# Two layer norms of a Mamba and attention block: means on column tiles, spreads on row tiles, 1/std by log and exp

**Profile.** One profiled execution on the slowest core, in us unless ns is written; L12 is line 12 of the kernel. 1 busy time (PEld: TensorE's weight loads), 2 busy tenths in 40 slices (PEclk: granted clock), 3 DMA queues, 4 the chain that ended last, 5 costly groups with the idle time before them and its releaser, 6 DMA issues. The chain is left out here.

```text
span 2634.2 us, 26813 instructions
## 1 busy us (share of the span) xinstructions
PE 2348.7 (89%) x9474; PEld 1014.0 (38%) x9474; DVE 1706.3 (65%) x1330; ACT 1057.0 (40%) x1203; POOL 1286.8 (49%) x546
## 2 busy tenths in 40 slices
PE   7987899878998789987768889999988899999998
PEld 3432343322433224332222245454431355555554
DVE  4799999999989999999995635554543411111111
ACT  3445554454544545445432434454432221111211
POOL 0689999999999999999982000000001200000000
PEclk9988999999999999999996699999995899999999
DMA  3211112211122111221112142322413021010110
GB/s 96 47 33 41 32 41 50 56 41 32 41 50 56 41 33 41 48 57 40 32 33 61 48 95 49 88 64 56 95 26 100 2 61 48 25 48 24 38 33 12
DMA packets 43314, 126.06 MB, mean 48 GB/s; under 512 B 11240, under 2 KB 12200, under 8 KB 42792
## 3 DMA queue, kind: packets, MB, share of 16 engines
q1 hardware_dynamic: 43176, 124.32, 19.1%
HBM read 32.99 MB, written 9.50 MB: 16 GB/s over the span
## 5 line engine op out<-in xcount | busy, mean ns | idle before, releaser
L704 POOL TENSOR_TENSOR hc<-hst,bc 128x1024 f32<-128x1024 f32 x384 | 908.6, 2386 | 114.4 <-DVE hst L641 108.4
L641 DVE TENSOR_TENSOR_SCAN hst<-pda,dbu 128x1024 f32<-128x1024 f32 x384 | 875.3, 2280 | 7.7 <-DVE dbu L632 7.5
L495 ACT ACTIVATE pda<-pda,a_neg 128x1024 f32<-128x1024 f32 x384 | 416.1, 1086 | 436.9 <-PE pda L328 433.7
L632 DVE TENSOR_TENSOR dbu<-pdtu,bc 128x1024 f32<-128x1024 f32 x384 | 461.8, 1203 | 57.7 <-PE pdtu L315 57.5
L328 PE MATMUL pda<-pdt,sel 128*128 128x512 f32 x768 | 290.1, 460 | 112.4 <-DVE hst L641 111.3
L315 PE MATMUL pdtu<-pdu,sel 128*128 128x512 f32 x768 | 312.3, 489 | 62.1 <-DVE dbu L632 60.0
L356 PE MATMUL py<-hc,ssum 128*32 128x256 f32 x3072 | 348.5, 526 | 17.2 <-POOL hc L704 16.6
L1672 DVE SCALAR_TENSOR_TENSOR termA<-pA,b,gA 128x1024 f32<-128x1024 f32 x16 | 20.6, 1285 | 462.7 <-PE pB L1537 462.7
L1579 ACT ACTIVATE hid<-ph,b 128x1024 f32<-128x1024 f32 x96 | 107.0, 1114 | 450.8 <-PE ph L1521 450.8
L328 PEld LDWEIGHTS pda<-pdt,sel 128*128 128x128 f32 x768 | 118.9, 195 | 369.6 <-DVE hst L641 273.2
L302 PE MATMUL pz<-xy,wbc 128*128 (+1 forms) x480 | 223.4, 553 | 6.1 <-issue 1.9
(11 more groups left out here) (209 smaller groups left out, 2575.7 us busy)
## 6 DMA issues: line engine op xcount, KB each, us to landing
pdt<-tH SPq DMA_DIRECT2D x48, 256.0 KB, 3.6
pdt<-tL SPq DMA_DIRECT2D x48, 256.0 KB, 4.3
pdu<-spW SPq DMA_DIRECT2D x48, 256.0 KB, 3.7
pdu<-spL SPq DMA_DIRECT2D x48, 256.0 KB, 4.3
stack<-hi SPq DMA_DIRECT2D x64, 128.0 KB, 2.4
stack<-lo SPq DMA_DIRECT2D x64, 128.0 KB, 2.4
gA<-gates_scratch SPq DMA_DIRECT2D x16, 512.0 KB, 4.4
udup<-xy SPq DMA_DIRECT2D x24, 256.0 KB, 4.6
```

The lines of the kernel that those rows point to most:

```text
L495: nc.scalar.activation(pda[u % 2][:], pda[u % 2][:], ACT.Exp, scale=a_neg[:, g:g + 1]).then_inc(decay_done, 1)
L632: nc.vector.tensor_tensor(dbu[u % 3][:], pdtu[:], bc[:, k, 0, :], ALU.mult).then_inc(dbu_done, 1)
L641: nc.vector.tensor_tensor_scan(o(hst[u % NH_ST]), o(pda[u % 2]), o(dbu[u % 3]), 0.0, ALU.mult, ALU.add).then_inc(scan_done, 1)
L704: nc.gpsimd.tensor_tensor(hc[u % N_HC][:], hst[u % NH_ST][:], bc[:, k, 1, :], ALU.mult).then_inc(hc_done, 1)
```

**Timings so far.**

| what | value |
|---|---|
| time before, median of 3 runs | 2626.6 us (2626.16 to 2626.78) |
| the profiled execution's own time | 2636.03 us |
| its span | 2634.2 us |
| TensorE busy over the span | 89% |
| VectorE, ScalarE, GpSimd busy | 65%, 40%, 49% |
| `scan_norm`, 1405.0 to 1523.8 us: TensorE busy, VectorE busy, granted clock | 98.47 us, 63.20 us, 0.62 |
| `ffn_norm`, 2010.0 to 2030.0 us: TensorE busy, VectorE busy, granted clock | 20.00 us, 8.25 us, 0.50 |
| `ffn_norm`, 1990.0 to 2010.0 us: share of the DMA engines, GB/s | 0.91, 288 |

**Computes.**

```python
# behind the scan, y: [B, H, W, 192]
mu = jnp.mean(yc, axis=-1, keepdims=True)
var = jnp.mean((yc - mu) ** 2, axis=-1, keepdims=True)
yc = (yc - mu) * jax.lax.rsqrt(var + LN_EPS) * ln_weight + ln_bias
...
return jax.nn.gelu(y, approximate=False)
...
def _ln_t(v, eps=1e-05):
    m = jnp.mean(v, axis=-1, keepdims=True)
    s = jnp.var(v, axis=-1, keepdims=True)
    return (v - m) / jnp.sqrt(s + eps)
...
x = x + scan_block(_gn(x))       # its tail is the norm and GELU above
t = _to_tokens(x)
t = t + _L1_attn_ref(_ln_t(t), ...)
t = t + _L1_ffn_ref(_ln_t(t), ...)
```

**Change tried.** The diff acts on `norm_phase` alone, and so on both norms.

- The means use 32 columns of weights and land as four groups of 32 rows in one PSUM bank, as the variances do. ScalarE copies the bank to SBUF, and TensorE spreads each group to 128 partitions with a matmul over its own 32 rows.
- The spread of 1/std uses 32-row matmuls too. The spreads of an image (1024 positions) fill one of three PSUM tiles of two banks, shared by means and 1/std.
- 1/std is `exp(-0.5 * ln(var + eps))` on ScalarE; the square root and VectorE's reciprocal are gone.
- Centring, squares and scaling are done for an image at once.
- VectorE centres both sets before it scales the first. The weight splits come behind both inversions.
- The residual adds of the first two images are on GpSimd, those of the last two on VectorE.

```diff
-        def ps(n):
-            return ctx.enter_context(nc.psum_tensor(f"{name}_{n}", [128, HALF], F32))
-
-        mean_w = sb("mean_w", [128, 128])
+        def ps(n, cols=HALF):
+            return ctx.enter_context(nc.psum_tensor(f"{name}_{n}", [128, cols], F32))
+
+        mean_w = sb("mean_w", [128, 32])
         eps = sb("eps", [128, 1])
         spread = sb("spread", [128, CS, 128])
-        sq = [[sb(f"sq{c}{i}", [n, HALF]) for i, (_, n) in enumerate(CT)] for c in range(CS)]
-        std = [sb(f"std{s}", [128, HALF]) for s in range(SETS)]
-        rstd = [sb(f"rstd{s}", [128, HALF]) for s in range(SETS)]
-        pm = [ps(f"pm{c}") for c in range(CS)]
-        pv = [ps(f"pv{s}") for s in range(SETS)]
-        pr = [ps(f"pr{i}") for i in range(2)]
-        ready, spread_in, mean_done, cen_done, sq_done, var_done, std_done, rstd_done, spread_done, norm_done = (sem(n) for n in (
-            "ready", "spread_in", "mean_done", "cen_done", "sq_done", "var_done", "std_done", "rstd_done", "spread_done", "norm_done"))
+        sq = [[sb(f"sq{s}{i}", [n, CS * HALF]) for i, (_, n) in enumerate(CT)] for s in range(n_sq)]
+        mean, log_var, rstd = (sb(n, [128, HALF]) for n in ("mean", "log_var", "rstd"))
+        pm, pv = ps("pm"), ps("pv")
+        wide = [ps(f"wide{i}", L) for i in range(3)]
+        ready, spread_in, mean_done, mean_copied, wide_full, cen_done, sq_done, var_done, rstd_done, norm_done = (sem(n) for n in (
+            "ready", "spread_in", "mean_done", "mean_copied", "wide_full", "cen_done", "sq_done", "var_done", "rstd_done", "norm_done"))
+        logs_done = sem("logs_done")
...
             def means(s):
                 if s >= SETS:
-                    pe.wait_ge(added, (s - SETS + 1) * CS)
-                for g in range(CS):
-                    c = s * CS + g
-                    if s:
-                        pe.wait_ge(cen_done, c - CS + 1)
-                    for i, (_, n) in enumerate(CT):
-                        last = nc.tensor.matmul(pm[g][:], mean_w[0:n, :], source(i, c), start=(i == 0), stop=(i == 1))
-                    last.then_inc(mean_done, 1)
-
-            def variances(s):
-                pe.wait_ge(sq_done, (s + 1) * CS)
-                if s >= SETS:
-                    pe.wait_ge(std_done, s - SETS + 1)
+                    pe.wait_ge(*added((s - SETS + 1) * IMG - 1))
+                if s:
+                    pe.wait_ge(mean_copied, s)
                 for i, (_, n) in enumerate(CT):
                     for g in range(CS):
-                        last = nc.tensor.matmul(pv[s % SETS][32 * g:32 * g + 32, :], mean_w[0:n, 0:32], sq[g][i][:],
+                        last = nc.tensor.matmul(pm[32 * g:32 * g + 32, :], mean_w[0:n, :], source(i, s * CS + g),
+                                                start=(i == 0), stop=(i == 1))
+                last.then_inc(mean_done, 1)
+
+            def widen(s, src, w_index):
+                for j in range(IMG):
+                    w = w_index(s * IMG + j)
+                    if w >= 3:
+                        pe.wait_ge(*wide_used(w - 3))
+                    for h in range(2):
+                        g = 2 * j + h
+                        last = nc.tensor.matmul(wide[w % 3][:, h * HALF:(h + 1) * HALF], spread[32 * g:32 * g + 32, g, :],
+                                                src[32 * g:32 * g + 32, :], start=True, stop=True)
+                    last.then_inc(wide_full, 1)
+
+            def widen_means(s):
+                if s == 0:
+                    pe.wait_ge(spread_in, DMA)
+                pe.wait_ge(mean_copied, s + 1)
+                widen(s, mean, wide_mean)
+
+            def variances(s):
+                pe.wait_ge(sq_done, (s + 1) * IMG)
+                if s:
+                    pe.wait_ge(rstd_done, s)
+                for i, (_, n) in enumerate(CT):
+                    for g in range(CS):
+                        last = nc.tensor.matmul(pv[32 * g:32 * g + 32, :], mean_w[0:n, :], sq[s % n_sq][i][:, g * HALF:(g + 1) * HALF],
                                                 start=(i == 0), stop=(i == 1))
...
-            def factors(s):
+            def widen_rstds(s):
                 pe.wait_ge(rstd_done, s + 1)
-                for g in range(CS):
-                    c = s * CS + g
-                    if c >= 2:
-                        pe.wait_ge(norm_done, c - 1)
-                    nc.tensor.matmul(pr[c % 2][:], spread[:, g, :], rstd[s % SETS][:], start=True, stop=True).then_inc(spread_done, 1)
...
+                widen(s, rstd, wide_rstd)
+
+            for s in range(0, rounds * SETS, 2):
+                means(s)
+                widen_means(s)
+                if s == 0:
                     means(s + 1)
-                if s == 0:
-                    pe.wait_ge(spread_in, DMA)
-                factors(s)
+                    widen_means(s + 1)
+                    variances(s)
+                else:
+                    variances(s)
+                    means(s + 1)
+                    widen_means(s + 1)
+                widen_rstds(s)
+                variances(s + 1)
+                widen_rstds(s + 1)
...
+            def copy_mean(s):
+                act.wait_ge(mean_done, s + 1)
+                if s:
+                    act.wait_ge(wide_full, wide_mean(s * IMG - 1) + 1)
+                nc.scalar.activation(mean[:], pm[:], ACT.Copy).then_inc(mean_copied, 1)
+
+            def squares(s, images=range(IMG)):
+                if s >= n_sq:
+                    act.wait_ge(var_done, s - n_sq + 1)
+                for j in images:
+                    m = s * IMG + j
+                    act.wait_ge(cen_done, m + 1)
+                    for i in range(2):
+                        last = nc.scalar.activation(sq[s % n_sq][i][:, j * L:(j + 1) * L], image(i, m), ACT.Square)
+                    last.then_inc(sq_done, 1)
+
+            def invert(s):
+                act.wait_ge(var_done, s + 1)
+                if s:
+                    act.wait_ge(wide_full, wide_rstd(s * IMG - 1) + 1)
+                nc.scalar.activation(log_var[:], pv[:], ACT.Ln, bias=eps[:]).then_inc(logs_done, 1)
+                act.wait_ge(logs_done, s + 1)
+                nc.scalar.activation(rstd[:], log_var[:], ACT.Exp, scale=-0.5).then_inc(rstd_done, 1)
...
             act.wait_ge(ready, 2)
...
+            copy_mean(0)
+            squares(0)
+            copy_mean(1)
+            if n_sq == 2:
+                squares(1, [0])
+                invert(0)
+                squares(1, [1])
+            else:
+                invert(0)
+                squares(1)
+            invert(1)
+            for n in range(len(splits)):
+                split(n)
+            if x1 is not None:
+                gelu(0)
+                gelu(1)
+                copy_mean(2)
+                squares(2)
+                invert(2)
+                copy_mean(3)
+                squares(3)
+                invert(3)
...
         @block.gpsimd
         def _(pool):
             for n, (src, high, low) in enumerate(splits):
                 pool.wait_ge(split_high, n + 1)
                 nc.gpsimd.tensor_tensor(low.bitcast(F32R), src, high, ALU.subtract)
+            if x1 is not None:
+                for b in range(IMG):
+                    pool.wait_ge(x_in[b], 2 * DMA)
+                    for i in range(2):
+                        pool.wait_ge(gelu_done, 2 * b + i + 1)
+                        v = xr[i][:, b * L:(b + 1) * L]
+                        nc.gpsimd.tensor_tensor(v, image(i, b), v, ALU.add).then_inc(added_first, 1)
...
+                for m in range(s * IMG, (s + 1) * IMG):
+                    w = wide_mean(m)
+                    dve.wait_ge(wide_full, w + 1)
                     for i, (_, n) in enumerate(CT):
-                        last = nc.vector.tensor_tensor(part(i, c), source(i, c), pm[g][0:n, :], ALU.subtract)
+                        last = nc.vector.tensor_tensor(image(i, m), source_image(i, m), wide[w % 3][0:n, :], ALU.subtract)
...
-            def invert(s):
-                dve.wait_ge(std_done, s + 1)
-                if s >= SETS:
-                    dve.wait_ge(spread_done, (s - SETS + 1) * CS)
-                nc.vector.reciprocal(rstd[s % SETS][:], std[s % SETS][:]).then_inc(rstd_done, 1)
-
...
-                for g in range(CS):
-                    c = s * CS + g
-                    dve.wait_ge(spread_done, c + 1)
-                    dve.wait_ge(cen_done, c + 1)
-                    dve.wait_ge(sq_done, c + 1)
+                for m in range(s * IMG, (s + 1) * IMG):
+                    w = wide_rstd(m)
+                    dve.wait_ge(wide_full, w + 1)
+                    dve.wait_ge(sq_done, m + 1)
                     for i, (_, n) in enumerate(CT):
-                        last = nc.vector.tensor_tensor(part(i, c), part(i, c), pr[c % 2][0:n, :], ALU.mult)
+                        last = nc.vector.tensor_tensor(image(i, m), image(i, m), wide[w % 3][0:n, :], ALU.mult)
```

(126 more changed lines are left out.)

**Predicted.** The prediction took the chain inside each layer norm, headed in the first by TensorE's mean matmuls, as the bound. Savings of 22 us and 9 us sum to 31 of 2626.6 us: 2596 us, range 2578 to 2614.

**Outcome.** Run time went down by 1.2%.

The changed kernel takes 2595.6 us (median of 4 runs, 2590.95 to 2601.42) against 2626.7 us (median of 4, 2626.16 to 2630.88): 31.1 us less. The ratio is 0.9875, with a 95% interval of 0.985 to 0.9901.

The account below looks back on a forecast made before the run.

Parts of the forecast that it names:

- first term: First norm: runs 113.9 us before; second round ends near 92 us after the change, 22 us saved.
- The main cause: the mean matmuls: Each set's chain: eight mean matmuls take about 15 us; becomes means 4, copy 1 and spread 2 us.
- The 32-row spreads overlap: Spreading of a set's means: estimated at 2 us if the four 32-row tiles overlap as the column tiles do.
- strongest way to a loss: Both norms: 32-row tiles don't overlap, 4 us per hand-over; added passes reload tables; low clock afterwards; 2634 us, slower chance 0.04.
- slower case: The 2634 us case; includes TensorE, idle between hand-overs, starting attention and feed-forward at the low clock.
- The second norm's term: Second norm, 58.4 us before: chain ends near 41 us, GpSimd's two low parts near 50; 9 us saved, not 17.
- Log and exp: Inversion in both norms: two ScalarE passes replace square root, reciprocal and handover; 3.35 us of reciprocal goes per set.
- The collision of the residual adds: First norm: GpSimd and VectorE adds collide, 64-row VectorE subtracts took 3.1 us beside GpSimd; included in the 92 us.

**Why the prediction was right.**

The forecast was 2596 us, by 22 us off the first norm and 9 us off the second; 2595.6 us was measured. The reason held: the means of each set, made on 32 columns and spread, no longer head the chain for 15 us. The first term was too small, and that the total agrees to within 1 us is luck.

**The main cause: the mean matmuls.** The forecast said that the 15 us of mean matmuls per set head the chain and shrink to about 7 us with copy and spread. In the changed kernel the eight matmuls take 2.5 to 3.8 us, the copy 0.60 us and the spread 2.09 us. With this part alone put into the kernel before, its order, square root and reciprocal kept, the two norms took 139.4 us instead of 173.4: 34.0 of the 38.1 us that the whole change takes off them, at a granted clock of 0.64 and 0.60 where the kernel before had 0.61 and 0.59. With the means alone undone in the changed kernel the norms took 181.3 us instead of 135.3, more than before the change. That is shown by both runs. What the rest adds on top is 4.1 us, nearly all in the first norm.

**The 32-row spreads overlap, but the forecast's gain does not hang on it.** The forecast's strongest way to a loss was that they don't, at 4 us for every hand-over, with 2634 us for the kernel. They do: four chunks took 2.09 us at a granted clock of 0.50, and 1.14 us at 1.00, where spreads over 128 rows took 3.70 us at 1.00, a ratio of 3.2. With spreads over 128 rows the norms took 9.7 us more than in the changed kernel, at a granted clock of 0.78 and 0.76 instead of 0.55 and 0.57. That is still 28.4 us less than before the change, and the kernel took 2601.5 us where the kernel before took 2624.7: the price of that way to a loss was put far too high, though the table loads and the low clock that it counted in did come. The Trainium skill, TensorEngine Tiling (Array Packing), section Theoretical Speedup, gives up to 4x where the small dimension is at most 32; the trace agrees, at 3.2x.

**The clock behind the norms.** The forecast's slower case also had attention and the experts start at the low clock. They do, as before: behind attention's first projection matmul, nine more start 0.43 us apart at a granted clock of 0.50 in the changed kernel, eight did so in the kernel before, and most of the later ones start 0.23 us apart in both. The experts' first twelve matmuls start 0.43 us apart in both, behind a first gap of 0.57 us. Attention took 466.2 us before and 466.5 after.

**The first norm's term was too small:** 22 us forecast, 27.8 us measured. The forecast put the start of the second round at 48 us into the norm and its length at 44 us. Measured in the changed kernel, the means of the second round start 42.5 us after the first matmul and the round takes 43.7 us, so that nearly all of the error lies in the first round. There the forecast had the first set scaled at 29 us, the second about ten us behind it, and GELU and the adds done at 48 us; measured were 27.2, 33.1 and 42.5 us. So the term that was mis-sized most is the distance between the two sets, 6.0 us where ten were forecast: 4 of the 5.5 us. The first set's own chain gave the other 1.8 us: its means, copy and centring were put at 4, 1 and 5 us and came to 2.6, 0.7 and 4.6, and two larger errors cancel. The inversion was put at 4 us and took 1.9, from the end of the variance matmuls to the finished 1/std, with no table loaded. Squares and variances were put at 6 us and took 8.4 (1420.98 to 1429.37), because TensorE spreads the second set's means from 1423.55 on, behind their copy, before it starts the first set's variances at 1425.57. In the second round tables are loaded, 1.28 us each: Ln's beside the variance matmuls, Exp's in the chain, and the same stretch took 2.7 us, still under the 4 forecast.

**The second norm's term was right:** 9 us forecast (58.4 us to near 50 makes 8.4), 10.3 us measured, and for the stated reason, that GpSimd's low weight halves end last. VectorE was forecast to end near 41 us and ended 39 us into the norm, GpSimd's two low parts, 13.29 us, were forecast near 50 and ended at 48.4 us. With the first split moved in front of the second set's squares the norm took 44.9 us instead of 48.7, though its last scaling ended 2.9 us later.

**Log and exp are not where the time went.** The forecast counted 3.35 us of reciprocal per set as gone. With square root and reciprocal put back into the changed kernel the first norm took 5.6 us more and the second 2.4 us less: 3.2 us net, where six reciprocals of 3.35 us make 20.1 us.

**The collision of the residual adds is real, and its price to the norm is not clear of noise.** The forecast had GpSimd's and VectorE's adds slow each other. Four adds on VectorE took 9.00 us beside GpSimd's, and 4.62 us in the kernel before, where GpSimd had none. With all eight on VectorE they took 9.16 us and the norm 84.5 us, against 86.6 and 85.5 us in two kernels that share them out: 1 to 2 us, where the same norm repeats to about 1.1 us. The Trainium skill, GPSIMD Engine Reference, section Specifications, has GpSimd contend with VectorE instructions that have two SBUF inputs; the trace agrees: VectorE's scalings, which read PSUM, took 4.61 us for four both beside GpSimd's low part and without it.

**Why the total agrees so closely.** The norms gave 38.1 us, 7 us more than forecast, and 31.1 us arrived in the medians. Half of the difference is in the parts that the change doesn't touch: they took 3.5 us more in the changed kernel's profiled execution (the scan at a granted clock of 0.95 instead of 0.96). The other half is between the profiled executions, whose spans are 34.6 us apart, and the medians: the profiled ones took 9.3 us more than the median before and 5.8 us more after. The runs of the changed kernel alone span 10.5 us, so both are within the spread, and no run here isolates them. Nothing in the forecast allowed for them: that they made up for the term that was too small is luck.

**What to carry to other kernels.**

A matmul whose result is the same on every output row is paid in full for each chunk; computed on 32 columns, four chunks side by side, and spread by 32-row matmuls, it took 5.0 to 6.6 us up to the first subtraction, copy included, where the mean matmuls alone had taken 15 to 16 us. It paid here because the means headed the chain. When a change speeds up one chain of a part that ends in a barrier, look for the engine that ends second: here GpSimd's weight halves, moved to the back by the same change, ended 9 us behind VectorE (48.4 against 39.1 us), and moving one of them forward won 3.7 us back. And where an untouched part wanders by 14 us, as the scan did, judge a change by the length of its own part.

**What the runs showed of the hardware.**

- The slower variant got the faster clock. With spreads over 128 rows TensorE was busy 60.85 us of the first norm at a granted clock of 0.78; with 32-row spreads 45.51 us at 0.55. The kernel before, busy 96.33 us there, had 0.61. The same eight variance matmuls took 3.80 us at 0.50 (1.2 GHz) and 2.06 us at 1.00 (2.4 GHz).
- Ln and Exp cost two table loads or none. The first two inversions of the first norm have none; behind the GELUs, and in all of the second norm, each inversion loads twice, 1.28 us each, once for Ln and once for Exp. The Trainium skill, ScalarE: Activation LUTs, section Table sets: the hidden batching unit, names a set that holds both, with one load for Ln and then Exp; the first two inversions, with no load between Ln and Exp, agree, and the other four, with a load ahead of each, don't. Which set each load names isn't seen in the trace.
- A kernel's scan part took between 1396.8 and 1410.8 us, at granted clocks of 0.98 to 0.95, with the same code.
